# Scatters issued without waits between them, a split shared chunk among the first expert transposes, and expert numbers packed eight to a word

**Profile.** The page is one execution under the profiler, slowest core; times in us unless marked ns, Lnnn a source line. Parts: engine busy times, 40 slices in busy tenths (PEclk is TensorE's granted clock), DMA queues, the critical chain, the costliest instruction groups (busy, mean ns, idle before and its releaser), DMA issues.

```text
span 247.5 us, 5128 instructions
## 1 busy us (share of the span) xinstructions
PE 226.2 (91%) x1440; PEld 195.1 (79%) x1440; DVE 148.7 (60%) x526; ACT 116.2 (47%) x298; POOL 137.0 (55%) x163
## 2 busy tenths in 40 slices
PE   7999999999899999999996699999999979999950
PEld 2578898798789889788994688888888867899950
DVE  2853462376555948659844666665666631699960
ACT  2272603932380731572342266776777752422460
POOL 0067688899788675566672045666656563003260
PEclk9999999999999999999999799999999999999995
DMA  5954763321411220221543235555555411982242
GB/s 169 371 180 109 229 196 83 97 82 39 127 47 43 88 87 0 88 84 65 205 162 82 69 113 166 148 160 153 166 162 150 131 51 11 381 214 79 86 162 93
DMA packets 21580, 31.72 MB, mean 128 GB/s; under 512 B 3248, under 2 KB 14257, under 8 KB 21556
## 3 DMA queue, kind: packets, MB, share of 16 engines
q1 hardware_dynamic: 17552, 22.46, 30.7%
q0 software_dynamic: 3456, 8.43, 9.9%
q10 hardware_dynamic: 548, 0.53, 0.6%
HBM read 19.70 MB, written 12.76 MB: 131 GB/s over the span
## 4 chain that ended last, share of the span: by engine, by line
PE 81%; DVE 8%; ACT 3%; issue 2%; DMA 2%; POOL 0%; POOLq 0%; DVEq 0%
PE bank L335 21%; PE bank L337 19%; PE bank L336 19%; PE bank L622 4%; PE bank L377 3%; PE bank L526 3%; DMA xt_raw<-in_xT 2%; PE bank L455 2%; PE bank L391 2%; PE bank L645 2%; PE bank L444 2%; PE bank L500 1%; PE bank L414 1%; PE bank L405 1%; PE bank L352 1%
## 5 line engine op out<-in xcount | busy, mean ns | idle before, releaser
L1404 POOL DMA_INDIRECT y_pairs<-x_t,dst x40 | 38.9, 973 | 36.9 <-DVE dst L1198 14.1
L1359 POOL DMA_INDIRECT x_slots<-x,slot x32 | 31.5, 984 | 15.9 <-DMA x_slots<-x,slot 7.7
L335 PE MATMUL bank<-wf_hi,ot_hi 128*128 x80 | 26.6, 333 | 2.4 <-DVE ot_lo L1200 1.9
L335 PE MATMUL bank<-x1t_hi,wf_hi 128*128 128x512 f32 x64 | 26.0, 407 | 0.7 <-DVE xt_raw L1052 0.5
L337 PE MATMUL bank<-x1t_hi,wf_lo 128*128 128x512 f32 x64 | 25.2, 395 | 0.0
L336 PE MATMUL bank<-x1t_lo,wf_hi 128*128 128x512 f32 x64 | 25.2, 393 | 0.0
L1340 POOL TENSOR_TENSOR wf_lo<-stage,wf_hi 128x512 fp32r<-128x512 f32 x18 | 23.1, 1284 | 1.4
L337 PE MATMUL bank<-wf_hi,ot_lo 128*128 x80 | 23.1, 289 | 0.0
L336 PE MATMUL bank<-wf_lo,ot_hi 128*128 x80 | 23.0, 287 | 0.0
L738 ACT ACTIVATE k_sb<-bank,cst 128x256 f32<-128x256 f32 x16 | 7.7, 480 | 30.6 <-PE bank L352 28.6
L1198 DVE SCALAR_TENSOR_TENSOR dst<-o_sb,te_f 128x1 f32 (+1 forms) x40 | 9.1, 226 | 21.0 <-ACT ot_hi L853 21.0
(11 more groups left out here) (181 smaller groups left out, 681.8 us busy)
## 6 DMA issues: line engine op xcount, KB each, us to landing
o_sb<-x_slots SPq DMA_DIRECT2D x40, 129.0 KB, 2.1
stage<-in_wffn SPq DMA_DIRECT2D x18, 256.0 KB, 2.7
x<-in_x SPq DMA_DIRECT2D x4, 512.0 KB, 6.7
out<-x SPq DMA_DIRECT2D x8, 256.0 KB, 2.1
xt_raw<-in_xT SPq DMA_DIRECT2D x3, 512.0 KB, 6.4
x_slots<-fill SPq DMA_DIRECT2D x9, 129.0 KB, 2.9
x<-in_watt SPq DMA_DIRECT2D x4, 256.0 KB, 6.2
k_sb<-y_pairs SPq DMA_DIRECT2D x2, 512.0 KB, 3.8
```

The source lines that it names most:

```text
L335: mm(o, w_hi, m_hi, start=start, stop=False, **more)
L1359: pool.indirect_dma_start(out=x_scat, out_offset=bass.IndirectOffsetOnAxis(ap=slot[:, j, t:t + 1], axis=0), in_=x1[:, t, :], in_offset=Non ...
L1404: pool.indirect_dma_start(out=y_scat, out_offset=bass.IndirectOffsetOnAxis(ap=dst[:, j:j + 1], axis=0), in_=ey[:, u, :], in_offset=None, b ...
```

**Starting point.**

- median of three runs: 249.2 us
- profiled execution, its own time: 249.33 us
- its span in the profile: 247.5 us
- TensorE matmul, busy share of the span: 91%
- VectorE / ScalarE / GpSimd, busy share: 60% / 47% / 55%
- TensorE on the chain that ended last: 81%
- granted TensorE clock, 133 to 137 us: 1.00
- granted TensorE clock, 137 to 142 us: 0.66
- granted TensorE clock, 143 to 200 us: 1.00
- block 3's `slot` written by VectorE (last of the four blocks): 114.85 us

**Task.**

```python
x = layernorm(x + attention(x))                       # 4 x 512 tokens, D = 256
probs = softmax(x @ w_gate)                           # 8 experts
topk_w, topk_ids = top_k(probs, 2)
topk_w = topk_w / sum(topk_w)
# per expert: (silu(gate) * up) @ w_down, 256 -> 2 x 128 -> 256
routed = sum over the two experts of topk_w * expert(x)
shared = (silu(x @ Wg) * (x @ Wu)) @ w_sh_down        # 256 -> 2 x 512 -> 256
out = layernorm(x + routed + shared)
```

**Patch.** Four things change. GpSimd no longer waits for a group of scatters to land before it issues the next one, and the order of its work around blocks 1 to 3 is another. The expert numbers lie eight to a word, five words in all; all five are fetched into registers ahead of the stage, among the shared products, and each tile's number is taken out of its register during the down product of an earlier tile. The second shared chunk of block 2 is split into four parts that stand between the word fetches and the first expert transposes. ScalarE and VectorE take their own parts of that chunk in a matching order. The wait of the down product on the low half of its activations is left to an earlier instruction.

```diff
-WORDS = NT // RING + 1
-WORD_TILES = RING + 2
-NTW = (WORDS + 1) * RING
+WORD_TILES = 8
+WORDS = NT // WORD_TILES
+NTW = NT + RING
...
-            return bank[(4, 7, 3, 6)[u]][:, 0:KD * P]
+            return bank[(4, 7, 6, 3)[u]][:, 0:KD * P]
...
-            def shared_gu(b, c, part=None):
+            def shared_gu(b, c, part=None, ks=range(KD)):
...
-                    for k in range(KD):
+                    for k in ks:
...
+            words = []
+
+            def experts_word():
+
+                q = len(words)
+                words.append(pe.value_load(te_i[0:1, q:q + 1], min_val=0, max_val=(1 << (E_BITS * WORD_TILES)) - 1))
+
+            def expert_of(j):
+                return pe.snap((words[j // WORD_TILES] >> (E_BITS * (j % WORD_TILES))) & (NE - 1))
...
-            shared_gu(2, 0)
+            pe.wait_ge(S["te_out"], 1)
+            shared_gu(2, 0, part=0)
+            experts_word()
+            shared_gu(2, 0, part=1)
+            experts_word()
             shared_dn(1, 0)
             shared_dn(1, 1)
-            shared_gu(2, 1)
...
-            def experts_of(q):
-
-                word = pe.value_load(te_i[0:1, bass.ds(q, 1)], min_val=0, max_val=(1 << (E_BITS * WORD_TILES)) - 1)
-                return [(word >> (E_BITS * n)) & (NE - 1) for n in range(WORD_TILES)]
...
-            def e_down(j, u, e):
-                pe.wait_ge(S["he_lo_out"], j + 1)
+            def e_down(j, u, e, later=None):
+
+                if j == NT - 1:
+                    pe.wait_ge(S["he_lo_out"], NT)
                 if j >= 1:
                     pe.wait_ge(S["ey_out"], j)
-                split3(y_bank[:, 0:D], he_hi[:, u % 2, :], he_lo[:, u % 2, :],
-                       ex_hi[:, bass.ds(e, 1), KD * 2 * IM:], ex_lo[:, bass.ds(e, 1), KD * 2 * IM:],
-                       True, True).then_inc(S["ey_mm"], 1)
-
-            pe.wait_ge(S["te_out"], 1)
+                w_hi, w_lo = (w[:, bass.ds(e, 1), KD * 2 * IM:] for w in (ex_hi, ex_lo))
+                mm(y_bank[:, 0:D], he_hi[:, u % 2, :], w_hi, start=True, stop=False)
+                mm(y_bank[:, 0:D], he_hi[:, u % 2, :], w_lo, start=False, stop=False)
+                e = expert_of(later) if later is not None else None
+                mm(y_bank[:, 0:D], he_lo[:, u % 2, :], w_hi, start=False, stop=True).then_inc(S["ey_mm"], 1)
+                return e
+
             pe.wait_ge(S["wf_split"], 2 * NCH)
-            expert0, expert1, expert2 = experts_of(0)[RING - 1:]
+            expert = [expert_of(0), expert_of(1), expert_of(2)]
+            shared_gu(2, 1, part=0, ks=[0])
+            experts_word()
+            shared_gu(2, 1, part=0, ks=[1])
+            experts_word()
             e_transposed(0, 0, 1)
             e_transposed(1, 1, 1)
+            shared_gu(2, 1, part=1, ks=[0])
+            experts_word()
+            shared_gu(2, 1, part=1, ks=[1])
+            pe.wait_ge(S["sres_out"], EARLY_B * 2)
+            e_transposed(2, 2, 1)
+            e_gate_up(0, 0, expert[0])
+            e_gate_up(1, 1, expert[1])
             pe.wait_ge(S["sh_out"], EARLY_B * CS + AHEAD)
-            e_transposed(2, 2, 1)
-            e_gate_up(0, 0, expert0)
-            pe.wait_ge(S["sres_out"], EARLY_B * 2)
             e_transposed(3, 3, 1)
-            e_gate_up(1, 1, expert1)
...
-            e_down(0, 0, expert0)
-
-
-            for i in range(NT // RING - 1):
-                experts = experts_of(i + 1)
-                for v in range(RING):
-                    s = i * RING + (v + 2)
-                    if s + 3 < NT:
-                        e_transposed(s + 3, (v + 1) % RING, i + 2 + (v + 1) // RING)
-                    e_gate_up(s + 1, (v + 3) % RING, experts[v + 2])
-                    e_h_transposed(s, (v + 2) % RING)
-                    e_down(s - 1, (v + 1) % RING, experts[v])
+            expert.append(e_down(0, 0, expert[0], 3))
+
+
+            for s in range(2, NT + 1):
+                if s + 3 < NT:
+                    e_transposed(s + 3, (s + 3) % RING, (s + 3) // RING + 1)
...
-                e_down(s - 1, (s - 1) % RING, experts[s - NT + 2])
+                expert.append(e_down(s - 1, (s - 1) % RING, expert[s - 1], s + 2 if s + 2 < NT else None))
...
             e_x_hi(0, 0)
             e_x_hi(1, 1)
+            shared_sg(2, 1)
             e_x_hi(2, 2)
+            shared_hh(2, 1)
             e_silu(0, 0)
+            e_silu(1, 1)
             e_x_hi(3, 3)
-            e_silu(1, 1)
...
-            def landed(b, part):
-                pool.wait_ge(S[f"scattered{b}"], 16 * TOPK * (TB // 2) * (part + 1))
-
...
             scatter(0, 1)
-            landed(0, 1)
             scatter(1, 0)
+            scatter(1, 1)
+            x1_norm(3)
             x1_lo(NB - 2)
-            x1_norm(3)
-            landed(1, 0)
-            scatter(1, 1)
-            landed(1, 1)
             scatter(2, 0)
-            landed(2, 0)
             scatter(2, 1)
-            landed(2, 1)
             scatter(3, 0)
             scatter(3, 1)
             x1_lo(NB - 1)
```

More of the change, by code:

```diff
@@ L488, in shared_gu @@
                                       k == 0, k == KD - 1)
-                if part != 0:
+                if part != 0 and ks[-1] == KD - 1:
                     last.then_inc(S["sgu_mm"], 1)
+            words = []
[4 more added lines that the diff above has]
+                return pe.snap((words[j // WORD_TILES] >> (E_BITS * (j % WORD_TILES))) & (NE - 1))
             def last_rows(t):
@@ L660, in _ @@
+            e_transposed(2, 2, 1)
+            e_gate_up(0, 0, expert[0])
+            e_gate_up(1, 1, expert[1])
             pe.wait_ge(S["sh_out"], EARLY_B * CS + AHEAD)
-            e_transposed(2, 2, 1)
-            e_gate_up(0, 0, expert0)
-            pe.wait_ge(S["sres_out"], EARLY_B * 2)
             e_transposed(3, 3, 1)
-            e_gate_up(1, 1, expert1)
             e_h_transposed(0, 0)
             e_transposed(4, 0, 2)
-            e_gate_up(2, 2, expert2)
+            e_gate_up(2, 2, expert[2])
@@ L682, in _ @@
-            experts = experts_of(WORDS - 1)
-            for s in range(NT - 2, NT + 1):
+            expert.append(e_down(0, 0, expert[0], 3))
+            for s in range(2, NT + 1):
+                if s + 3 < NT:
+                    e_transposed(s + 3, (s + 3) % RING, (s + 3) // RING + 1)
                 if s + 1 < NT:
-                    e_gate_up(s + 1, (s + 1) % RING, experts[s - NT + RING])
+                    e_gate_up(s + 1, (s + 1) % RING, expert[s + 1])
                 if s < NT:
@@ L845, in _ @@
             activation(warm[:, 1:2], warm[:, 0:1], ACT.Silu)
-            for c in range(AHEAD):
-                shared_sg(2, c)
-                shared_hh(2, c)
+            shared_sg(2, 0)
+            shared_hh(2, 0)
             def e_x_hi(j, u):
@@ L1115, in column @@
                 def column(n):
-                    return te_f[0:1, :].rearrange("p (q w) -> p q w", w=RING)[:, n // RING:n // RING + WORDS, n % RING]
+                    return te_f[0:1, RING - 1:RING - 1 + NT].rearrange("p (q w) -> p q w", w=WORD_TILES)[:, :, n]
                 link(v.tensor_copy(te_w[:, :], column(WORD_TILES - 1)))
@@ L1131, in weights, with e_x_lo, e_h, e_h_lo @@
                 dve.wait_ge(S["wtop_out"], 1)
+            def e_x_lo(j, u):
+                dve.wait_ge(S["xe_hi_out"], j + 1)
+                v.scalar_tensor_tensor(dst[:, bass.ds(j, 1)], xg[:, u, D + 1:DT], te_f[:, bass.ds(j + (RING - 1), 1)],
+                                       xg[:, u, D:D + 1], ALU.not_equal, ALU.add).then_inc(S["dst_out"], 1)
+                v.tensor_tensor(xe_lo[:, u, :, :], xe_bank(u).rearrange("p (k n) -> p k n", k=KD),
+                                xe_hi[:, u, :, :].bitcast(F32), ALU.subtract).then_inc(S["xe_lo_out"], 1)
+            def e_h(j, u):
+                dve.wait_ge(S["eg_out"], j + 1)
+                v.tensor_tensor(eh[:, u % 2, :], bank[u % 2][:, IM:2 * IM], eg[:, u % 2, :], ALU.mult
+                                ).then_inc(S["eh_out"], 1)
+            def e_h_lo(j, u):
+                dve.wait_ge(S["he_hi_out"], j + 1)
+                v.tensor_tensor(he_lo[:, u % 2, :], h_bank[:, 0:P], he_hi[:, u % 2, :].bitcast(F32),
+                                ALU.subtract).then_inc(S["he_lo_out"], 1)
             for b in range(NB - 1):
@@ L1184, in _ @@
             shared_out(1, 0)
-            shared_out(1, 1)
-            shared_h(2, 1)
-            shared_lo(2, 1)
             dve.wait_ge(S["wf_split"], 2 * NCH)
@@ L1193, in _ @@
                                     ).then_inc(S["diag_out"], 1)
[L1195 to L1211, removed]
+            shared_out(1, 1)
             e_x_lo(0, 0)
             e_x_lo(1, 1)
+            shared_h(2, 1)
             e_x_lo(2, 2)
+            shared_lo(2, 1)
             e_h(0, 0)
+            e_h(1, 1)
             e_x_lo(3, 3)
-            e_h(1, 1)
             e_h_lo(0, 0)
```

**Effect.** Run time went down by 2.8%.

The changed kernel takes 243.39 us (median of four runs, 241.78 to 247.46) against 249.27 us for the kernel before; the ratio is 0.9722 with a 95% interval of 0.9665 to 0.9779. In a second set of runs it took 242.53 us, ratio 0.9716 (0.9662 to 0.9769). Where few runs stand behind a median, a disturbed (slow) one can lift it; the ratios leave such runs out and are the better number. The profiled execution took 242.8 us.

The account below looks back on a forecast made before the run. TensorE was taken to bound the kernel where the change acts. The terms, 6 - 1.5 + 4 - 1.5 = 7 us off 249.2, gave 242.2 us, with a range of 238.5 to 246.5.

Parts of the forecast that it names:

- 6 us saved by fetches that leave the stage: Expert stage: nine word fetches leave the steady stage, saving about 6 us at 0.7 us each.
- 1.5 us lost to decoding: Expert stage: two register operations per tile in the middle of the down product, 0.04 us for each of 38 tiles.
- 4 us saved at the start of the stage by early rows and the split chunk: Start of the expert stage: first expert product 3 us sooner, and 1 us more if the clock stays up.
- 1.5 us lost to five fetches among the shared products: Shared products ahead of the expert stage: five word fetches cost back 0.3 us each, 1.5 us.
- The price of a fetch, read as 0.7 us from the excess of two tiles: Expert stage: tiles after a fetch come after 1.84 and 1.67 us instead of 1.41, some 0.7 us lost per word.
- the last scatter would go out some 3.5 us sooner: GpSimd ahead of the stage: three pauses of 5.9 us disappear, and about 3.5 us of that reaches the final scatter.
- the first expert product start near 135 us: Start of the expert stage: shared products run while rows land and are split, so it starts near 135 instead of 138.04.
- the slots of the last block to come at 115.0 us as before: Ahead of the final scatter: the last block's slots come at 115.0 us, limiting the scatter's gain to about 3.5 us.

**Why the total came out right and several of its steps did not.**

The prediction was 242.2 us as a sum of four terms: 6 us saved by fetches that leave the stage, 1.5 us lost to decoding, 4 us saved at the start of the stage by early rows and the split chunk, and 1.5 us lost to five fetches among the shared products. Measured: 243.39 us and 242.53 us in two sets of runs, ratios 0.9722 and 0.9716. That the total is right is partly luck. For the expert stage the sum had 4.5 us (6 less 1.5); the stretch from the first to the last down product shrank by 7.65 us, from 61.93 to 54.28. For all that lies ahead of it the sum had 2.5 us (4 less 1.5); the first down product came not sooner but 1.16 us later, at 143.69 us against 142.53. The two misses, 3.2 and 3.7 us, nearly cancel.

**The main cause of the gain: word fetches out of the expert stage.** With the words alone (packed by eight and fetched among the shared products, with GpSimd's order and the shared chunk as before) the kernel went from 249.47 to 243.77 us, ratio 0.9747 (0.9690 to 0.9804), within the noise as much as the whole change does. The price of a fetch, read as 0.7 us from the excess of two tiles, was about right. The kernel before makes ten fetches behind the first down product, where the prediction counted nine, and its stage shrank by 0.77 us for each. With four of the five fetches moved from the shared products back into the stage, in the kernel that has the subtraction in its old place, the time rose from 238.69 to 241.29 us, 0.65 us each (0.45 by the ratios, 0.70 by the stretch from the first to the last down product, 55.16 against 57.95 us). That kernel keeps the down product without its wait, so the dropped wait is not what these fetches cost.

The trace lists the fetches, first of the kernel before, then of the changed one (count; shortest, median and longest in ns; first and last start in us):

```profile
L627 PEldq TENSOR_LOAD <-te_i x11: 296/303/518, 129.4 to 199.8; - x11
L497 PEldq TENSOR_LOAD <-te_i x5: 300/308/492, 125.7 to 137.7; - x5
```

The Trainium skill, page DMA: Bandwidth & Descriptors, section Latency and other measured facts, gives about 600 ns as the floor of a `tensor_load`. The load's own time in these traces differs, with a median of 0.30 us, and the measurement decides; the time that the kernel loses to a fetch in the stage, 0.65 us, is near the page's figure.

**The decoding was priced at 1.5 us and costs nothing that shows.** The prediction counted two new register operations for each tile. Plain tiles of the changed kernel follow each other by 1.40 to 1.41 us, as before. Without those of the fetches, the trace has 350 register instructions on TensorE in the stage before the change and 315 after it, and none of them at the source line that decodes. Of one of the two kinds there are 120 either way; in the changed kernel the down product has a line of its own:

```profile
L335 PEldq FUSED_REGOPS  x120: 46/53/60, 137.9 to 204.4; - x120
```

```profile
L335 PEldq FUSED_REGOPS  x80: 46/56/65, 138.5 to 194.7; - x80
L662 PEldq FUSED_REGOPS  x40: 46/46/46, 143.6 to 197.9; - x40
```

**The fetches among the shared products were priced at 0.3 us each and cost next to nothing.** From the first shared chunk of block 2 to the second TensorE takes 8.53 us before the change, without a fetch, and 8.63 us after it with two. Where three fetches stand inside the whole second chunk, its four groups of products start 0.69 to 0.71 us apart, as they do without any. Why the same fetch costs so much more inside the stage, no run here shows.

**The start of the stage: the mechanism was right, the condition was not met.** The prediction said that without the pauses the last scatter would go out some 3.5 us sooner and the first expert product start near 135 us. In the changed kernel the last scatter went out at 128.80 us against 127.92 before, and the first expert product began at 139.46 against 138.04. The step that failed is the one that took the slots of the last block to come at 115.0 us as before; they came at 119.08. With GpSimd's subtraction back in its old place they came at 114.02, the last scatter went out at 123.75 and the first expert product began at 134.23, much as the prediction had it.

**What was not in the sum: the moved subtraction slows VectorE.** The change also put GpSimd's subtraction for block 2 behind the third norm. There it runs beside VectorE's routing chain, whose cast and comparisons take 1.11 and 1.33 us in place of 0.20 and 0.29. TensorE then waits 0.54 and 1.75 us and has a clock of 0.72 for 6 us, and from the cast to the second shared chunk of block 2 it takes 34.93 us in place of 31.38. With the subtraction put back ahead of the norm, the cast and the comparisons take 0.19 and 0.29 us, the clock stays at 1.00, that stretch is 31.56 us, and the kernel takes 238.69 us, ratio 0.9594 (0.9549 to 0.9639), against 0.9716 (0.9662 to 0.9769) with it behind. That is 3.8 us between the medians of 242.53 and 238.69 and 3.0 between the ratios. In every trace with the subtraction beside the chain, three in all, the stretch is 34.57 us or longer; in the ten others it is 31.4 to 31.7.

That one engine holds back the other is read from the ends: the cast ends about with GpSimd's first subtraction, the comparisons just after the second. The Trainium skill, page SBUF — State Buffer, section Who interferes with whom, says that VectorE and GpSimd share a pair of ports under an exclusive lock, that casts can come to contend for it, and that a VectorE operation with two inputs in SBUF contends there with a GpSimd instruction that reads SBUF. The traces agree: the cast took 1.10 to 1.11 us in the three in which a subtraction overlapped it and 0.17 to 0.20 in the others, and the last index search, which began beside the subtraction in the changed kernel, kept its 0.16 us. Which port is held, no run here shows.

**The two parts at the start need each other.** The prediction added the early rows and the split chunk as if each had its own worth. With the words ahead and the subtraction in its old place, the kernel took 243.77 us with neither (ratio 0.9747), 243.85 with early scatters alone (0.9813), 244.39 with the split alone (0.9780) and 238.69 with both (0.9594). With late rows TensorE only comes to a longer wait (2.34 us), after which the clock falls to 0.79 and the half chunk runs at about half pace; with early rows and a whole chunk, VectorE still has the chunk's halves and the diagonals ahead of tile 0, and TensorE waits 3.18 us for it.

**What to carry to other kernels.**

When a change reorders an engine that is off the critical path, look at what will now run beside its new place: a short instruction of 0.2 us on VectorE paid for most of a GpSimd instruction of 1.3 us, and TensorE paid again with its clock. Two waits that end close together have to be removed together; test them as a square of four kernels, since each one alone may show nothing. Before pricing new register work, count the register instructions in a trace: source that decodes more often need not run more of them.

**What was not expected of the hardware.**

VectorE's cast of 128x8 elements took 1.11 us beside a GpSimd subtraction of 128x512 and 0.17 to 0.20 us without it; the two comparisons of 128x32 took 1.33 against 0.29. A fetch of a word into a register cost TensorE about 0.65 us among the expert products of 256 columns, though the load itself lasts 0.30 us; two of them among the shared products cost 0.1 us together.

An idle stretch of about 1.75 us on TensorE, behind one of 0.54, was followed by a granted clock of 0.72 over the next 6 us, with products at the pace of 1.2 GHz for part of it. So a stall of 2.3 us, where 0.5 us had stood before, cost 3.5 us by the time the second shared chunk began.
